# Routed experts on one core: GpSimd's wait for the second scatter moved within a tile, and an expert's weight splits spread over four tiles

## The chip, the cores and the metric

One core of a Trainium2 chip runs the whole kernel. The metric is device time in microseconds (us), the median of several executions; three executions of the kernel before took 6893.57 to 6913.5 us. One execution was also taken with a hardware trace, and all rows below are from that one.

## What is computed

The input is 4096 tokens of width 1024. A quantised attention-like product is added to them first (not touched here). Then comes a mixture of experts, of which this is the part that matters:

```python
scores = sigmoid(x @ gate_w)                       # 32 experts in 4 groups
# the two best groups are masked off, then the best 6 experts of a token are taken
xs = x_exp[argsort(selected_experts)]              # 4096 * 6 rows, sorted by expert
g = ragged_dot(xs, w_gate, group_sizes)            # 1024 -> 704
u = ragged_dot(xs, w_up, group_sizes)              # 1024 -> 704
d = ragged_dot(silu(g) * u, w_down, group_sizes)   # 704 -> 1024
expert_out = sum(d * weights)                      # back to the rows of the tokens
shared = silu(x @ sw_gate) * (x @ sw_up) @ sw_down
out = x + expert_out + shared
```

Weights and rows are float32. The kernel splits each into a high and a low float16 half and makes three products (high by high, high by low, low by high).

## The kernel before

The attention, the shared expert and the routing take the first two thousand microseconds. The rest is the routed stage, which the change touches: 200 tiles of 128 rows in two lanes of 64. Tiles follow the list of rows sorted by expert; a lane belongs to one expert, so a tile at a border can serve two. Two experts' split weights lie in the two buffers of `wts`. Every engine runs its own program and they meet in semaphores. `n` counts tiles and `N_R` is the first routed one; `r` is the same count from zero.

**TensorE (PE).** For tile n: wait until the tile's weights are ready (`weights_ready`) and its first transposed half of the rows has landed (`xh_in[0]`); make the gate and up product `gate_up(n)` (into `ps_gu`, which ScalarE must have emptied of the tile before); in its middle say `xh_used` and wait for the second half `xh_in[1]`; then wait for the transposed hidden rows of the tile before (`ht_in`) and make `down(n - 1)` (into `ps_d`). Both are recorded at line 989.

**ScalarE (ACT).** For tile n: after `xh_used` issue the transposing DMA `turn_x(n + 1, 0)` of the next tile's rows (line 1290, needs its gather landed), after `gate_up(n)` the second one; then silu (1294), the up half to `hid` (1328, `take_up`), then the float16 high half of GpSimd's product (1300), then the transposing DMA `turn_h(n)` (1308, needs `down(n - 1)` done); then `evict_weighted(n - 1)` (1324), which copies `ps_d` to `dout` and so waits until both scatters of the tile before that have landed (`y_out`).

**GpSimd (POOL).** For tile n: wait until both scatters of the tile n - 2 have landed; `list_y` (716) computes the rows that tile n - 1 goes to, one index list for each lane; `hidden(n)` (734) multiplies silu by up; `low_of_hidden(n)` (738, 739) takes the low half; `gather_x(n + 2)` copies an index list (707) and gathers rows from HBM by an indirect DMA (710); `add_y` issues the indirect, accumulating DMA of lane 0 of tile n - 1 into the output (727, after the evict), waits until that has landed, and issues the one of lane 1.

**VectorE (DVE).** In the routed stage it only splits weights: `split_piece` waits for a staged float32 piece, writes the high half (1662) and then the low half (1664). An expert has 14 pieces: eight of gate and up (1408 columns), six of down (1024 columns). The loop waits until all tiles of an expert are done (`done_tab` against `down_done`), splits all 14 pieces of the expert two further on into the buffer that came free, and says `weights_ready`. It does so for 30 experts.

**SyncE (SP).** It loads the pieces in order into four staging places, each as soon as the piece four before it has been split (`conv_done`). So four pieces are always loaded ahead, and the other loads go at the pace of the splits.

Of the kernel before, what the change touches and what calls it, by code (L numbers as in the profile page):

```python
# [24 lines left out]
I32 = mybir.dt.int32  # L25
U32 = mybir.dt.uint32
ALU = mybir.AluOpType
ACT = mybir.ActivationFunctionType
AX = mybir.AxisListType
ds = bass.ds  # L30
# [3 lines left out]
E, TOPK, GROUPS, TOPG = 32, 6, 4, 2  # L34
# [9 lines left out]
LANES = 2  # L44
# [19 lines left out]
CHUNKS = KH + KM  # L64
STAGES = 4
BUF_UNIT = 64

FP8_MAX, ACT_EPS, W_EPS, LN_EPS = 448.0, 1e-4, 1e-6, 1e-5
EXP_MASK = 0x7F800000
# [32 lines left out]
def build(nc, x, ctx_in, gate_w, w_gate, w_up, w_down, sw_gate, sw_up, sw_down, out):  # L102
# [10 lines left out]
    with ExitStack() as stack:  # L113
        def sb(name, shape, dt):
            return stack.enter_context(nc.sbuf_tensor(name, shape, dt))
# [4 lines left out]
        def sem(name):  # L120
            return stack.enter_context(nc.semaphore(name))
# [43 lines left out]
        lanes_e, ends, first_slot = (sb(n, [P, E], F32) for n in ("lanes_e", "ends", "first_slot"))  # L165
        ends_t = sb("ends_t", [1, E], F32)
# [3 lines left out]
        tile_tab = sb("tile_tab", [1, SLOT_TILES + 1], I32)  # L170

        done_tab = sb("done_tab", [1, E], I32)
        count_tab = sb("count_tab", [1, 2], I32)


# [37 lines left out]
        def s_down_weights(half, k, at=0, end=H):  # L213
# [88 lines left out]
        hid_done, hid_high, hid_low, ht_in, down_done, d_free, d_out = (sem(n) for n in (  # L302
            "hid_done", "hid_high", "hid_low", "ht_in", "down_done", "d_free", "d_out"))

        act_turn, dve_turn, pool_turn = (sem(n) for n in ("act_turn", "dve_turn", "pool_turn"))
# [11 lines left out]
        N_R = 2 * TT  # L317
        N_ALL = N_R + FULL
        N_MAX = N_R + SLOT_TILES
# [22 lines left out]
        def cast_of(o, c):  # L342

            return c + 1 if o == HALF_B else CHUNKS_B + piece(o, c) - chunks_before[SECOND] + 1
# [5 lines left out]
        def stage_of(o, c):  # L350

            return piece(o, c) % STAGES

        def landed(o, c):

            return sum(48 if g < KH else 32 for g in range(piece(o, c) + 1) if g % STAGES == stage_of(o, c))
# [174 lines left out]
        def _(pool):  # L531
# [170 lines left out]
            def gather_x(n, free):  # L702
                r = n - N_R
                if free:
                    for h in range(2):
                        pool.wait_ge(xh_in[h], n * 16 - N_R * 16)
                g.tensor_copy(x_now[:, :], lists[:, ds(r, 1), 0:1].rearrange("p a c -> p (a c)")).then_inc(x_index, 1)  # L707
                pool.wait_ge(x_index, r + 1)
                pool.sem_inc(pool_turn, 1)
                g.indirect_dma_start(out=xin[:, :, :].rearrange("p a d -> p (a d)"), out_offset=None, in_=rows_x,  # L710
                                     in_offset=bass.IndirectOffsetOnAxis(ap=x_now[:, 0:1], axis=0),
                                     bounds_check=T - 1, oob_is_err=False).then_inc(xin_in, 16)

            def list_y(r):

                g.tensor_tensor(y_now[:, :], lists[:, ds(r, 1), 0:1].rearrange("p a c -> p (a c)").to_broadcast([P, LANES]),  # L716
                                other_lane[:, :], ALU.add).then_inc(y_index, 1)

            def add_y(r, lane):

                if lane == 0:
                    pool.wait_ge(y_index, r + 1)
                    pool.wait_ge(d_free, r + (TT + 2))
                else:
                    pool.wait_ge(y_out, r * LANES * 16 + lane * 16)
                pool.sem_inc(pool_turn, 1)
                g.indirect_dma_start(out=o_rows, out_offset=bass.IndirectOffsetOnAxis(ap=y_now[:, lane:lane + 1], axis=0),  # L727
                                     in_=dout[:, :], in_offset=None, bounds_check=T - 1,
                                     oob_is_err=False, compute_op=ALU.add).then_inc(y_out, 16)

            def hidden(n):
                pool.wait_ge(up_done, n - (N_R - 1))
                pool.wait_ge(silu_done, n + 1)
                g.tensor_tensor(hid_flat[:, 0:M], hid_flat[:, 0:M], sil_flat[:, 0:M], ALU.mult).then_inc(hid_done, 1)  # L734

            def low_of_hidden(n):
                pool.wait_ge(hid_high, n + 1)
                g.tensor_tensor(hid_hl[:, M:M + M_LAST], hid_flat[:, K_LAST:M], hid_hl[:, K_LAST:M], ALU.subtract)
                g.tensor_tensor(hid_hl[:, M + M_LAST:], hid_flat[:, 0:K_LAST], hid_hl[:, 0:K_LAST],  # L739
                                ALU.subtract).then_inc(hid_low, 1)  # L740

            def tile(n, second=False):

                if not second:
                    pool.wait_ge(y_out, n * LANES * 16 - (N_R + 1) * LANES * 16)
                list_y(n - (N_R + 1))
                hidden(n)
                low_of_hidden(n)
                gather_x(n + 2, free=True)
                add_y(n - (N_R + 1), 0)  # L750
                add_y(n - (N_R + 1), 1)

# [13 lines left out]
            with pool.Fori(N_R + 2, N_ALL) as n:  # L766
                tile(n)
            with pool.Fori(N_ALL, N_MAX) as n:
                with pool.If(n < n_tiles):
                    tile(n)  # L770
# [9 lines left out]
        def _(pe):  # L780
# [275 lines left out]
            def entry_of(n):  # L1056

                entry = pe.value_load(tile_tab[0:1, ds(n - N_R, 1)], min_val=1, max_val=16 * BUF_UNIT - 1)
                bits = [(entry >> (6 + i)) & 1 for i in range(2 * LANES)]
                return entry & (BUF_UNIT - 1), bits[:LANES], bits[LANES:]  # L1060

# [364 lines left out]
        def _(dve):  # L1426
            v = nc.vector
# [210 lines left out]
            def hidden(n, m, up):  # L1638
                dve.wait_ge(silu_done, n + 1)
                v.scalar_tensor_tensor(out=hid_flat[:, 0:m], in0=up, scalar=HSCALE / WSCALE, in1=sil_flat[:, 0:m],  # L1640
                                       op0=ALU.mult, op1=ALU.mult).then_inc(hid_done, 1)

            def low_of_hidden(n, m):
                dve.wait_ge(hid_high, n + 1)
                v.tensor_tensor(hid_hl[:, m:2 * m], hid_flat[:, 0:m], hid_hl[:, 0:m], ALU.subtract).then_inc(hid_low, 1)
# [9 lines left out]
            def split_piece(o, c, buf, pair=0, m=M):  # L1655

                cols, at = (2 * m, c * 2 * m) if c < KH else (H, KH * 2 * m + (c - KH) * H)
                st = stage_of(o, c)
                raw = stage[:, st, 0:cols]
                high, low = (wts[:, buf, half, at:at + cols] for half in range(2))  # L1660
                dve.wait_ge(stage_in[st], pair * PAIR_LANDED + landed(o, c))
                v.tensor_scalar(high, raw, WSCALE, 1.0, ALU.mult, ALU.mult).then_inc(cast_done, 1)  # L1662
                dve.wait_ge(cast_done, pair * PAIR + cast_of(o, c))
                v.scalar_tensor_tensor(out=low, in0=raw, scalar=WSCALE, in1=high, op0=ALU.mult,  # L1664
                                       op1=ALU.subtract).then_inc(conv_done, 1)
# [9 lines left out]
            def routing():  # L1675

                step = Chain(dve, route_step, 0)
# [5 lines left out]
                for d in range(1, GROUPS):  # L1683
                    n = GROUPS - d
# [70 lines left out]
                for k in range(TOPK):  # L1755
# [9 lines left out]
                                            in1=top_idx[:, :, :], op0=ALU.mult, op1=ALU.add))  # L1765
# [15 lines left out]
                step(v.tensor_scalar(ends_t[0:1, :], ends_t[0:1, :], 0.5 - 0.5 / LANES, 2.0 ** 23, ALU.add, ALU.add))  # L1781
                step(v.tensor_scalar(ends_t[0:1, :], ends_t[0:1, :], -2.0 ** 23, float(N_R), ALU.add, ALU.add))
                v.tensor_copy(done_tab[0:1, :], ends_t[0:1, :])
                v.tensor_copy(count_tab[0:1, 0:1], ends_t[0:1, E - 1:E])
                v.tensor_scalar(count_tab[0:1, 1:2], ends_t[0:1, E - 1:E], -(N_R + 1.0), None, ALU.add)
                for lane in range(LANES):
# [2 lines left out]
                for lane in range(LANES):  # L1789
# [4 lines left out]
                                            op1=ALU.add))  # L1794
                step(v.scalar_tensor_tensor(out=tile_tab[0:1, 0:SLOT_TILES], in0=buf_tab[0], scalar=BUF_UNIT,
                                            in1=ready_tab[LANES - 1], op0=ALU.mult, op1=ALU.add))
                step(v.scalar_tensor_tensor(out=tile_tab[0:1, 1:], in0=buf_tab[0], scalar=4 * BUF_UNIT,
                                            in1=tile_tab[0:1, 1:], op0=ALU.mult, op1=ALU.add))
# [49 lines left out]
            with dve.Fori(0, E // 2 - 1) as q:  # L1848
                for u in range(2):
                    done = dve.value_load(done_tab[0:1, ds(q * 2 + u, 1)], min_val=1, max_val=N_MAX)  # L1850
                    dve.wait_ge(down_done, done)
                    dve.sem_inc(dve_turn, 1)
                    for c in range(CHUNKS):
                        split_piece(EVEN + u, c, u, q)
                    dve.wait_ge(conv_done, q * PAIR + chunks_before[EVEN + u] + CHUNKS)
                    dve.sem_inc(weights_ready, 1)
# [22 lines left out]
```

## Time and profile before

| what | value |
|---|---|
| median of 3 executions | 6900.41 us (6893.57 to 6913.5) |
| the profiled execution's own time | 6897.7 us |
| its span, first to last instruction | 6896.1 us |
| mean granted TensorE clock | 0.971 |
| busy in the span: PE, POOL, DVE, ACT | 91%, 36%, 28%, 19% |
| HBM read and written | 509.45 MB and 310.81 MB |

The routed stage takes the span from about 2006 us on. Its average shares tell little: tiles in which DVE splits weights and tiles in which it doesn't look different, and are read apart.

### The profile page before, as it was taken

The numbers are of one execution on the slowest core, as the hardware profiler recorded it, in microseconds if no ns is written. First come the engines' busy times: TensorE is split into PE (matmuls) and PEld (weight loads), VectorE is DVE, ScalarE is ACT, GpSimd is POOL, SyncE is SP. The second block draws the span as 40 slices with busy tenths as digits, with TensorE's granted clock in tenths as the row PEclk, the third lists the DMA queues.
The fourth block names the chain that finished last, engine by engine and source line by source line (L and its number), as shares of the span: only waits on it lengthen the run. The fifth ranks groups of instructions, "written<-read, shape, count | busy, mean of one in ns | idle before, by whom it ended". The sixth has DMA issues, their size and how long they took to land.

```text
span 6896.1 us, 146321 instructions
## 1 busy us (share of the span) xinstructions
PE 6283.2 (91%) x52518; PEld 3492.5 (51%) x52519; DVE 1945.2 (28%) x2647; ACT 1301.5 (19%) x1944; POOL 2498.5 (36%) x2118
## 2 busy tenths in 40 slices
PE   3999899999999899999998999999899999989987
PEld 1555544455555555555554555555455555555554
DVE  7887342111121212212232112122222121232120
ACT  3766511100001111111111111111111111111111
POOL 4444507530003333333343333333333333333333
PEclk9999999999999999999999999999999999999998
DMA  2555544444346666666666666666766666666653
GB/s 89 165 164 176 165 99 106 111 122 125 99 121 132 139 133 129 129 128 132 132 158 146 131 131 128 132 130 144 143 137 141 135 129 131 139 153 145 132 116 65
DMA packets 1094939, 907.72 MB, mean 132 GB/s; under 512 B 872672, under 2 KB 874976, under 8 KB 1094880
## 3 DMA queue, kind: packets, MB, share of 16 engines
q1 hardware_dynamic: 177920, 437.42, 20.7%
q10 hardware_dynamic: 814912, 234.19, 19.2%
q0 software_dynamic: 102048, 235.35, 17.8%
q8 instruction: 34, 0.56, 0.0%
q14 instruction: 25, 0.20, 0.0%
HBM read 509.45 MB, written 310.81 MB: 119 GB/s over the span
## 4 chain that ended last, share of the span: by engine, by line
DMA 42%; PE 17%; issue 14%; POOL 13%; ACT 4%; ACTq 4%; DVE 4%; POOLq 1%; SPq 0%; DVEq 0%
DMA out<-dout,y_now 40%; PE ps_gu L794 10%; PE ps_d L794 6%; POOL hid L734 5%; POOL hid_hl L739 4%; ACTq L1308 3%; ACT dout L1324 2%; DMA wts<-in_ctx 1%; POOL list_rows L677 1%; PE ps_gu L989 1%; ACT wts L1178 1%; POOL x_now L707 1%; PE ps_d L989 1%; POOL xin L710 0%; DMA rows_x<-dout 0%
## 5 line engine op out<-in xcount | busy, mean ns | idle before, releaser
L989 PE MATMUL ps_gu<-wts,xT 128*64 (+2 forms) x28800 | 2942.8, 366 | 216.6 <-DMA xT<-xin 193.3
L989 PEld LDWEIGHTS ps_gu<-wts,xT 128*64 128x64 f16 x28800 | 1706.0, 111 | 1446.4 <-issue 326.0
L989 PE MATMUL ps_d<-wts,hT 128*64 (+1 forms) x13600 | 1553.8, 388 | 191.8 <-DMA hT<-hid_hl 150.1
L1662 DVE TENSOR_SCALAR wts<-stage 128x1408 f16<-128x1408 f32 (+2 forms) x447 | 384.3, 860 | 3510.4 <-PE ps_d L989 3239.8
L989 PEld LDWEIGHTS ps_d<-wts,hT 128*64 128x64 f16 x13600 | 815.7, 112 | 897.0 <-issue 277.7
L727 POOL DMA_INDIRECT out<-dout,y_now x400 | 679.6, 1699 | 1426.1 <-DMA out<-dout,y_now 1131.4
L794 PE MATMUL ps_gu<-wts,xT 128*128 128x512 f16 (+1 forms) x5328 | 937.9, 337 | 16.6 <-ACT s_out L1222 7.1
L1664 DVE SCALAR_TENSOR_TENSOR wts<-stage,wts 128x1408 f16<-128x1408 f32 (+2 forms) x447 | 746.0, 1669 | 15.4
L794 PEld LDWEIGHTS ps_gu<-wts,xT 128*128 128x128 f16 x5328 | 521.9, 98 | 419.7 <-issue 11.2
L1294 ACT ACTIVATE sil<-ps_gu 128x704 f32<-128x704 f32 (+2 forms) x264 | 193.1, 731 | 2391.1 <-issue 1657.2
L1300 ACT ACTIVATE hid_hl<-hid 128x704 f16<-128x704 f32 (+2 forms) x264 | 201.7, 764 | 1824.5 <-POOL hid L734 1763.9
L716 POOL TENSOR_TENSOR y_now<-lists,other_lane 128x2 int32<-128x2 int32 x200 | 53.8, 269 | 1214.9 <-DMA out<-dout,y_now 1198.0
L794 PE MATMUL ps_d<-wts,hT 128*128 128x512 f16 x1728 | 385.1, 380 | 11.7 <-ACT dout L1314 11.7
L1324 ACT ACTIVATE dout<-ps_d,lists 128x1024 f32<-128x1024 f32 x200 | 222.9, 1114 | 794.0 <-issue 766.6
L734 POOL TENSOR_TENSOR hid<-hid,sil 128x704 f32<-128x704 f32 x200 | 356.4, 1782 | 42.7 <-ACT hid L1328 42.7
L794 PE MATMUL ps_d<-wts,xin 128*128 128x512 f16 x1536 | 351.6, 383 | 14.4 <-issue 11.4
L710 POOL DMA_INDIRECT xin<-rows_x,x_now x202 | 262.9, 1301 | 205.2 <-POOL x_now L707 179.3
L739 POOL TENSOR_TENSOR hid_hl<-hid,hid_hl 128x640 f16<-128x640 f32 x200 | 305.3, 1527 | 0.0
L794 PEld LDWEIGHTS ps_d<-wts,hT 128*128 128x128 f16 x1728 | 168.8, 98 | 215.2 <-issue 17.9
L1640 DVE SCALAR_TENSOR_TENSOR hid<-ps_gu,sil 128x512 f32<-128x512 f32 (+1 forms) x64 | 48.5, 758 | 740.5 <-ACT sil L1294 740.5
L794 PEld LDWEIGHTS ps_d<-wts,xin 128*128 128x128 f16 x1536 | 150.0, 99 | 186.2 <-issue 19.3
L707 POOL COPY x_now<-lists 128x1 int32 (+1 forms) x202 | 90.4, 448 | 399.7 <-DMA xT<-xin 399.4
(175 smaller groups left out, 2713.7 us busy)
## 6 DMA issues: line engine op xcount, KB each, us to landing
stage<-in_L_ffn_w_down SPq DMA_DIRECT2D x384, 256.0 KB, 7.6
stage<-in_L_ffn_w_gate SPq DMA_DIRECT2D x256, 352.0 KB, 3.7
stage<-in_L_ffn_w_up SPq DMA_DIRECT2D x256, 352.0 KB, 4.5
wts<-in_x SPq DMA_DIRECT2D x64, 512.0 KB, 4.2
rows_x<-wts SPq DMA_DIRECT2D x64, 512.0 KB, 3.5
xT<-cols_x ACTq DMA_DIRECT2D x63, 512.0 KB, 3.8
wts<-in_ctx SPq DMA_DIRECT2D x32, 512.0 KB, 4.0
cols_x<-xT SPq DMA_DIRECT2D x32, 512.0 KB, 4.0
```

Of the source, the lines that this page charges most:

```text
L710: g.indirect_dma_start(out=xin[:, :, :].rearrange("p a d -> p (a d)"), out_offset=None, in_=rows_x, in_offset=bass.IndirectOffsetOnAxis(ap ...
L727: g.indirect_dma_start(out=o_rows, out_offset=bass.IndirectOffsetOnAxis(ap=y_now[:, lane:lane + 1], axis=0), in_=dout[:, :], in_offset=Non ...
L734: g.tensor_tensor(hid_flat[:, 0:M], hid_flat[:, 0:M], sil_flat[:, 0:M], ALU.mult).then_inc(hid_done, 1)
L739: g.tensor_tensor(hid_hl[:, M + M_LAST:], hid_flat[:, 0:K_LAST], hid_hl[:, 0:K_LAST], ALU.subtract).then_inc(hid_low, 1)
L794: ins = nc.tensor.matmul(dst[c], left, right[c], start=(first and a == 0), stop=(last and a == 2))
L989: return nc.tensor.matmul(dst[at:end], left[:, at:end], right, start=start, stop=stop, tile_position=(0, at))
L1294: a.activation(sil_flat[:, 0:m], ps[:, 0:m], ACT.Silu, scale=1.0 / WSCALE).then_inc(silu_done, 1)
L1300: a.activation(hid_hl[:, 0:m], hid_flat[:, 0:m], ACT.Copy).then_inc(hid_high, 1)
L1308: act.dma_start_transpose(to, hid_hl[:, 0:2 * m]).then_inc(ht_in, 16)
L1324: a.activation(dout[:, :], ps_d_flat, ACT.Copy, scale=lists[:, ds(r, 1), 1:2].rearrange("p a c -> p (a c)").bitcast(F32)).then_inc(d_free, 1)
L1662: v.tensor_scalar(high, raw, WSCALE, 1.0, ALU.mult, ALU.mult).then_inc(cast_done, 1)
L1664: v.scalar_tensor_tensor(out=low, in0=raw, scalar=WSCALE, in1=high, op0=ALU.mult, op1=ALU.subtract).then_inc(conv_done, 1)
```

## The change

There are two parts. On GpSimd the wait for both scatters of tile n - 2, and `list_y`, stand after the product, the low half and the gather of tile n, in place of ahead of them. On VectorE the 14 pieces of an expert are no longer split in one go: before pieces 4, 7 and 10 it loads a number from a new table and waits until that many tiles are done: one, two and three tiles beyond the point at which the expert's buffer came free, but never later than one tile short of the first tile that needs the weights (the `min`). The table is made once, beside the other tables of the routing.

```diff
+PACE_AT = (4, 7, 10)
...
+        pace_tab = sb("pace_tab", [1, len(PACE_AT), E], I32)
...
             def tile(n, second=False):
 
+                hidden(n)
+                low_of_hidden(n)
+                gather_x(n + 2, free=True)
                 if not second:
                     pool.wait_ge(y_out, n * LANES * 16 - (N_R + 1) * LANES * 16)
                 list_y(n - (N_R + 1))
-                hidden(n)
-                low_of_hidden(n)
-                gather_x(n + 2, free=True)
                 add_y(n - (N_R + 1), 0)
                 add_y(n - (N_R + 1), 1)
...
                 v.tensor_copy(done_tab[0:1, :], ends_t[0:1, :])
+
+                step(v.tensor_scalar(lanes_e[0:1, :], ends[0:1, :], 1.0 / LANES, 0.5 / LANES - 0.5, ALU.mult, ALU.add))
+                step(v.tensor_scalar(lanes_e[0:1, :], lanes_e[0:1, :], 2.0 ** 23, N_R - 1 - 2.0 ** 23, ALU.add, ALU.add))
+                for j in range(len(PACE_AT)):
+                    v.scalar_tensor_tensor(out=pace_tab[0:1, j, 0:E - 1], in0=ends_t[0:1, 0:E - 1], scalar=j + 1.0,
+                                           in1=lanes_e[0:1, 1:E], op0=ALU.add, op1=ALU.min)
...
                     for c in range(CHUNKS):
+                        if c in PACE_AT:
+                            j = PACE_AT.index(c)
+                            paced = dve.value_load(pace_tab[0:1, j:j + 1, ds(q * 2 + u, 1)].rearrange("p a c -> p (a c)"),
+                                                   min_val=1, max_val=N_MAX)
+                            dve.wait_ge(down_done, paced)
+                            dve.sem_inc(dve_turn, 1)
                         split_piece(EVEN + u, c, u, q)
```

## Rows read from the trace of the kernel before

**Rows 1.** Costliest groups: busy us, mean ns of one, idle before and its releaser.

```profile
L989 PE MATMUL ps_gu<-wts,xT 128*64 (+2 forms) x28800 | 2942.8, 366 | 216.6 <-DMA xT<-xin 193.3
L989 PE MATMUL ps_d<-wts,hT 128*64 (+1 forms) x13600 | 1553.8, 388 | 191.8 <-DMA hT<-hid_hl 150.1
L1662 DVE TENSOR_SCALAR wts<-stage 128x1408 f16<-128x1408 f32 (+2 forms) x447 | 384.3, 860 | 3510.4 <-PE ps_d L989 3239.8
L1664 DVE SCALAR_TENSOR_TENSOR wts<-stage,wts 128x1408 f16<-128x1408 f32 (+2 forms) x447 | 746.0, 1669 | 15.4
```

**Rows 2.** Who waited for whom: us in total, times, longest.

```profile
POOL y_now L716 <- DMA out<-dout,y_now: 1198.0, 198, 16.0
```

**Rows 3.** Timeline of PE: gate and up of the fourth and the two-hundredth routed tile.

```profile
2113.47 14.43 PE L989 MATMUL ps_gu<-wts,xT 128*64 x144
...
6821.49 14.45 PE L989 MATMUL ps_gu<-wts,xT 128*64 x144
```

**Rows 4.** Timeline of a tile without splits: start, us, instruction, idle before.

```profile
4008.69 0.75 ACT L1328 ACTIVATE hid<-ps_gu 128x704 f32<-128x704 f32 x1
4008.96 1.58 POOL L727 DMA_INDIRECT out<-dout,y_now  x1 [5.30 <-DMA out<-dout,y_now]
...
4010.76 14.45 PE L989 MATMUL ps_gu<-wts,xT 128*64 x144
4015.33 0.19 POOL L716 TENSOR_TENSOR y_now<-lists,other_lane 128x2 int32<-128x2 int32 x1 [4.79 <-DMA out<-dout,y_now]
4015.51 1.67 POOL L734 TENSOR_TENSOR hid<-hid,sil 128x704 f32<-128x704 f32 x1
...
4019.92 1.41 ACTq L1308 DMA_TRANSPOSE hT<-hid_hl  x1
...
4021.63 1.11 ACT L1324 ACTIVATE dout<-ps_d,lists 128x1024 f32<-128x1024 f32 x1 [3.55 <-issue]
...
4025.04 7.51 PE L989 MATMUL ps_d<-wts,hT 128*64 x68
...
4032.51 14.45 PE L989 MATMUL ps_gu<-wts,xT 128*64 x144
```

**Rows 5.** Timeline of the first tile with splits, a little later.

```profile
4054.28 14.45 PE L989 MATMUL ps_gu<-wts,xT 128*64 x144
4054.53 0.89 DVE L1662 TENSOR_SCALAR wts<-stage 128x1408 f16<-128x1408 f32 x1 [123.37 <-PE ps_d L989]
...
4059.56 2.33 POOL L734 TENSOR_TENSOR hid<-hid,sil 128x704 f32<-128x704 f32 x1
...
4070.76 2.67 POOL L727 DMA_INDIRECT out<-dout,y_now  x1 [0.31 <-issue]
...
4070.86 9.22 PE L989 MATMUL ps_d<-wts,hT 128*64 x68 [2.14 <-DMA hT<-hid_hl]
...
4082.41 14.45 PE L989 MATMUL ps_gu<-wts,xT 128*64 x144 [2.32 <-DMA xT<-xin]
```

**Rows 6.** Stretches without and with splits: PE, PEld, DVE, ACT, POOL busy, clock, DMA, GB/s.

```profile
4000.00:4054.00 54.00, 54.00 (x528) 30.93 (x524) 0.00 (x0) 9.13 (x11) 19.19 (x19) 1.00 0.52 97
4054.00:4100.00 46.00, 38.39 (x360) 21.55 (x356) 34.31 (x28) 5.22 (x6) 20.17 (x16) 0.96 0.94 248
```

**Rows 7.** Load queue from 2200 to 6700 us (packets, MB, share); landings of line 1290.

```profile
q1 hardware_dynamic: 115968, 264.56, 20.7%
...
DMA to landing us min/median/max: 3.0/4.4/21.8
```

**Rows 8.** Timeline of DVE: first, last but one and last of 30 bursts of splits.

```profile
2200.56 1.15 DVE L1662 TENSOR_SCALAR wts<-stage 128x1408 f16<-128x1408 f32 x1 [128.73 <-PE ps_d L989]
...
6457.52 0.90 DVE L1662 TENSOR_SCALAR wts<-stage 128x1408 f16<-128x1408 f32 x1 [104.75 <-PE ps_d L989]
...
6582.44 0.90 DVE L1662 TENSOR_SCALAR wts<-stage 128x1408 f16<-128x1408 f32 x1 [81.03 <-PE ps_d L989]
```

**Rows 9.** The line that makes the last table beside the new one.

```profile
L1782 DVE TENSOR_SCALAR ends_t<-ends_t x1: 170/170/170, 1052.3 to 1052.3; 1x32 f32<-1x32 f32 x1
```

## The prediction

> **What bounds the kernel now.** I read the costliest groups first. The reader sees that the routed stage belongs to TensorE: its two groups on line 989 hold 2942.8 + 1553.8 = 4496.6 us of matmul, with 216.6 + 191.8 = 408.4 us of idle time in front of them, most of it ended by the transposing DMAs of the rows and of the hidden rows [rows 1]. So the gain can only come out of that idle time and of what it does to the clock.
>
> Next comes the size of the loss. From the fourth to the two-hundredth gate and up there are 196 tiles in 6821.49 - 2113.47 = 4708.0 us, 24.0 us each [rows 3]. A tile without splits takes 4032.51 - 4010.76 = 21.75 us, with PE never idle [rows 4]. 196 of these would be 4263 us, so 445 us are lost. (A quiet tile that is 0.1 us shorter than this one would make it 20 us more.) There are 30 bursts of splits between 2200.56 and 6582.44 us [rows 8], and the loss sits there: 14.8 us for each. The rows of a burst show how: its first tile takes 4082.41 - 4054.28 = 28.13 us, 6.4 over the quiet one. PE waits 2.14 us for the hidden rows, 2.32 us for the next tile's rows, and `down` takes 9.22 us in place of 7.51 [rows 4, 5]. The granted clock of that stretch is 0.96 against 1.00, so part of it ran at 1.2 in place of 2.4 GHz after the idle time [rows 6].
>
> Last, why the DMAs come late. There are two reasons, one for each part of the change. (a) In every tile GpSimd stands idle before `list_y`, 1198.0 us over 198 tiles, for the second scatter [rows 2]. In the quiet tile the up half is ready at 4008.69 + 0.75 = 4009.44, but the product starts at 4015.51 [rows 4]. `hT` is then issued at 4019.92 and needed at 4025.04: 5.1 us for issue and landing, which just does. Anything that stretches this chain shows on PE. (b) In a burst it is stretched: the product takes 2.33 us in place of 1.67 and a scatter's issue 2.67 in place of 1.58 [rows 4, 5], and the 16 DMA engines are busy 0.94 in place of 0.52 of the time, at 248 in place of 97 GB/s [rows 6]. The transposes of line 1290 usually land in 4.4 us, but up to 21.8 [rows 7].
>
> **The change part by part.**
>
> *The wait.* With the product at 4009.5 to 4010.6 (after the scatter's issue, 4008.96 + 1.58 = 4010.54) it is 5 to 6 us earlier; low half, `hT`, evict, gather and scatters of the tile follow it, as all hang on it in program order. The 5.1 us ahead of `down` become 10 to 11. The wait itself goes behind the gather: `hT`, issued right after the low half, would go at about 4015 and the gather after it, and the second scatter has landed by 4015.33 [rows 4], so the wait costs next to nothing. Queued behind it are `list_y` and the two scatters, and for those ScalarE's evict, which waits for the same scatters anyway. The loop that is left on GpSimd is scatter, landing, scatter, product. GpSimd waits 5.30 us for the first scatter to land [rows 4] and can't take the next product meanwhile; but both scatters move forward with the evict, so in a quiet tile this loop has the 5 to 6 us to spare. In quiet tiles PE does not idle, so there this part is worth nothing; in a burst it covers the 2.14 us of the hidden rows and, as the gather is earlier too, about the 2.32 of the rows.
>
> *The pacing.* A piece costs 0.860 + 1.669 = 2.53 us of DVE [rows 1], 14 pieces at least 35 us, longer than a tile. In fours and threes it is 7.6 to 10.1 us at the start of each of four tiles. The loads follow the splits: all loads of the window hold 20.7% of 4500 us, 931 us, 31 us for each of 30 experts [rows 7]. A quiet tile keeps the engines busy 0.52 x 21.75 = 11.3 us [rows 6]. Before, 31 us of loads fell into some two tiles: 31 + 22.6 = 54 us of work for 43.5, more than there is time for, and that is why the rows' transposes queue. Over four tiles it is 31 + 45 = 76 us for 87. Within these the groups are uneven: the splits of pieces 0 to 3 let pieces 4 to 7 load, and those of 10 to 13 the next expert's first four, all wide ones of 704 KB, some 10 us; the other two groups let three narrow ones load, some 5.5 us. So two of the four tiles are still full (11.3 + 10.1 = 21.4 of 21.75) and two are easy.
>
> What is left in the full tiles has no row. Bounds: nothing, if the 10 to 11 us ahead of `down` hold; 2.14 us in each of the four tiles, as in the first tile of a burst today, where loads have run for just as long [rows 5], if they don't. I take half of 2.14 for one tile an expert, nearer to nothing because the margin doubles: 1.07 x 30 = 32 us; the upper bound is 2.14 x 4 x 30 = 257 us.
>
> *Weights in time.* The last four pieces are let go three tiles after the buffer came free and need up to 4 x 2.53 = 10.1 us. The bursts lie (6582.44 - 2200.56) / 29 = 151 us apart, 136 without their loss, 6.3 tiles: two tiles or more to spare. The shortest gap, 6582.44 - 6457.52 = 125 us, is five tiles [rows 8]; there the last group can meet its need head on. I take 8 us for the whole run (0 to 20).
>
> *Small things.* Three loads of a number and three waits for each expert sit on DVE, idle 3510.4 us before its splits [rows 1]: nothing. The new table's five operations are like the one of 0.170 us at 1052.3 us [rows 9], some 950 us before the first routed tile: nothing, and at most 2 us without that cover. The start (three tiles, with a burst of its own that isn't paced) and the tail after the last tile I leave as they are; the start could give up to 10 us.
>
> Sum: 445 - 32 - 8 = 405 us. Against the profiled execution's own 6897.7 that is 6493; the median of the runs shown is 6900.4, 2.7 above, so 6495.
>
> **A rule against it.** The row: while DVE splits, the product takes 2.33 in place of 1.67 us and a scatter's issue 2.67 in place of 1.58, 0.7 and 1.1 us more [rows 4, 5]; for six instructions of GpSimd a tile that is at most 6.6 us, about what the moved wait frees. The Trainium skill, "SBUF — State Buffer", section "SBUF: two separate sides", states that VectorE and GpSimd share a port pair as an exclusive lock, and that whichever starts second waits for the other's whole instruction. By that rule spreading the splits spreads the blocking over twice as many tiles; the second rival below is what it would make of this kernel, and the rows (0.7 to 1.1 us, not a whole split) agree with it only in part.
>
> **The rivals.**
>
> *The loads still crowd out the transposes.* Two tiles of four are full by my own sum, and a share of engines says nothing of which queue is served first. For it: landings of up to 21.8 us [rows 7]. Against it: the first tile of a burst, with 10 us of loads in it, loses 6.4 us and not more, without the earlier product. At the upper bound, 257 + 8 us of the 445 stay: 180 us gained, 6718. Chance 0.17, for 6570 to 6730.
>
> *GpSimd is blocked in four tiles in place of two: slower.* If each of GpSimd's six instructions of a tile waited for a whole low half, 1.669 us [rows 1], the chain would be 10.0 us longer, 3.9 more than the 6.1 freed at best (4015.51 - 4009.44 [rows 4]), and with 30 x 4 paced tiles that is 468 us: 6493 + 468 = 6961. It decides from 6.1 + 405 / 120 = 9.5 us a tile on, where the gain of the sum is used up. Against it: the 0.7 to 1.1 us of today, and that a group lasts at most 10 us, so that not all six can fall into it. Chance 0.06.
>
> *It does nothing.* If the loss came from the bytes of an expert, however spread, the 445 us would stay and the time with them, 6897. Against it: quiet tiles lose nothing at 0.52 busy. Chance 0.03.
>
> **How the numbers follow.** The forecast has 0.70, for 6420 (445 us and the start's 10 saved is 6443, less 20 for the measure of the quiet tile) to 6570; the rest, 0.04, is for other mixtures above it. The range 6420 to 6640 takes in the forecast and some half of the first rival, and leaves out about 0.17. A difference of 0.3% (21 us) is what a measurement can tell from no change. Faster 0.91, the same 0.03, slower 0.06.
>
> **What would show it.** Idle before `list_y` falls from 1198 to under 200 us and the product follows the up half within 2 us. The idle time of the two groups of line 989 falls from 408 to under 100 us; a tile without splits stays at 21.6 to 21.75. DVE has four groups of splits an expert, each under 11 us, and waits for `down` before three more of them. DMA in the four tiles is 0.75 to 0.95 busy. I would be wrong if PE waited for `weights_ready` at many borders, if `xT` or `hT` stayed late in the tiles with wide loads, or if the scatters' loop held the evict or the product.

## The result, and the profile after

The changed kernel takes 6444.93 us (6433.57 to 6451.97, 4 runs) against 6896.99 (6891.48 to 6913.5, 4 runs) of the kernel before in the same series: a ratio of 0.9329, with a 95% interval of 0.931 to 0.9348. 452 us were gained where 405 were forecast; 6495 was forecast, 50 us too slow. The profiled execution has a span of 6448.8 us.

The lines that matter here stand two lower in the changed kernel: 989 of [rows 1] is 991 here, 727 is 729 and 1662 is 1664. The costliest groups after (busy us, mean ns of one, idle before and its releaser):

```profile
L991 PE MATMUL ps_gu<-wts,xT 128*64 (+2 forms) x28800 | 2891.1, 362 | 31.4 <-DMA xT<-xin 24.9
...
L991 PE MATMUL ps_d<-wts,hT 128*64 (+1 forms) x13600 | 1509.5, 380 | 38.9 <-issue 38.9
...
L736 POOL TENSOR_TENSOR hid<-hid,sil 128x704 f32<-128x704 f32 x200 | 372.6, 1863 | 470.7 <-ACT hid L1330 470.6
```

TensorE's idle time before the two groups fell from 408.4 us [rows 1] to 70.3, and their busy time from 4496.6 to 4400.6 us, as less of it ran at the lower clock (the mean granted clock went from 0.971 to 0.99). GpSimd's product now waits for ScalarE's up half, which it needs, and no longer for a scatter: its idle time before `list_y`, of which 1198.0 us went to the second scatter [rows 2], is 18.8 us.

The chain of work says the same in one line. Before the change, the share of the span that its chain spent in DMA was 42%, nearly all of it the scatters (40%); after, TensorE has 82%. The first line is before, the second after:

```profile
DMA 42%; PE 17%; issue 14%; POOL 13%; ACT 4%; ACTq 4%; DVE 4%; POOLq 1%; SPq 0%; DVEq 0%
PE 82%; DMA 5%; issue 4%; DVE 4%; POOL 2%; ACT 2%; ACTq 1%; DVEq 0%; SPq 0%; POOLq 0%
```

A tile in which splits begin, by the timeline (start, us, instruction, idle before), beside [rows 5]:

```profile
2195.68 0.75 ACT L1330 ACTIVATE hid<-ps_gu 128x704 f32<-128x704 f32 x1
...
2196.60 1.67 POOL L736 TENSOR_TENSOR hid<-hid,sil 128x704 f32<-128x704 f32 x1 [4.77 <-ACT hid L1330]
...
2200.52 14.43 PE L991 MATMUL ps_gu<-wts,xT 128*64 x144
...
2200.93 0.89 DVE L1664 TENSOR_SCALAR wts<-stage 128x1408 f16<-128x1408 f32 x1 [122.89 <-PE ps_d L991]
2201.01 1.42 ACTq L1310 DMA_TRANSPOSE hT<-hid_hl  x1
...
2207.02 2.88 POOL L729 DMA_INDIRECT out<-dout,y_now  x1 [1.03 <-issue]
...
2214.78 7.51 PE L991 MATMUL ps_d<-wts,hT 128*64 x68
...
2222.12 14.43 PE L991 MATMUL ps_gu<-wts,xT 128*64 x144
```

The product starts 0.17 us after the up half ends (2196.43), where it was 6.1 us behind [rows 4]. `hT` is issued 13.8 us before `down` begins, where it was 5.1. The scatter's issue still takes 2.88 us beside the splits, but nothing waits for it in time: the tile takes 2222.12 - 2200.52 = 21.60 us, as a quiet one.

The four tiles of that expert, and what follows, in windows (busy us of PE, PEld, DVE, ACT and POOL, granted clock, DMA share, GB/s), beside [rows 6]:

```profile
2200.00:2222.00 22.00, 22.00 (x220) 12.70 (x216) 9.81 (x8) 3.31 (x4) 12.39 (x9) 1.00 0.91 204
2222.00:2244.00 22.00, 22.00 (x220) 12.79 (x218) 7.38 (x6) 3.31 (x4) 12.08 (x9) 1.00 0.75 164
2244.00:2266.00 22.00, 22.00 (x220) 12.79 (x218) 6.62 (x7) 3.31 (x4) 10.92 (x10) 1.00 0.71 160
2266.00:2287.00 21.00, 21.00 (x210) 12.17 (x208) 7.04 (x8) 3.31 (x4) 9.42 (x7) 1.00 0.91 218
2287.00:2330.00 43.00, 43.00 (x426) 25.00 (x424) 0.00 (x0) 6.62 (x8) 16.07 (x17) 1.00 0.51 91
```

The prediction had two full tiles and two easy ones: they are the first and the last (0.91) and the two between (0.75, 0.71; the last is just under the 0.75 to 0.95 that it gave). TensorE is busy throughout, at the full clock.

The stretch of [rows 3] after the change:

```profile
2113.83 14.44 PE L991 MATMUL ps_gu<-wts,xT 128*64 x144
...
6374.25 14.45 PE L991 MATMUL ps_gu<-wts,xT 128*64 x144
```

It is 4260.4 us, 447.6 shorter than before. The other 4 us or so of the gain lie at the start of the routed stage, by one trace each: from its first gate and up to the fifth it took 107.1 us before and 102.7 after.

### The profile page after: what moved, and what is told of

It reads as the page before. It is cut to its first block, busy times and chain, and to the rows that moved or that the text cites. A ratio compares the mean times of both kernels' runs of the same rounds, so it can differ in the third digit from the quotient of the medians.

```text
span 6448.8 us, 146776 instructions
## 1 busy us (share of the span) xinstructions
PE 6175.2 (96%) x52518; PEld 3480.8 (54%) x52519; DVE 1865.8 (29%) x2652; ACT 1301.5 (20%) x1944; POOL 2617.6 (41%) x2118
## 4 chain that ended last, share of the span: by engine, by line
PE 82%; DMA 5%; issue 4%; DVE 4%; POOL 2%; ACT 2%; ACTq 1%; DVEq 0%; SPq 0%; POOLq 0%
PE ps_gu L991 43%; PE ps_d L991 21%; PE ps_gu L796 11%; PE ps_d L796 6%; DMA xT<-xin 3%; POOL list_rows L679 1%; DMA wts<-in_ctx 1%; ACT wts L1180 1%; ACTq L1217 0%; DVE amax L1445 0%; DVE xin L1469 0%; DVE wts L1548 0%; ACT L1200 0%; POOL wts L579 0%; DMA rows_x<-dout 0%
## 5 line engine op out<-in xcount | busy, mean ns | idle before, releaser
L991 PE MATMUL ps_gu<-wts,xT 128*64 (+2 forms) x28800 | 2891.1, 362 | 31.4 <-DMA xT<-xin 24.9
L991 PE MATMUL ps_d<-wts,hT 128*64 (+1 forms) x13600 | 1509.5, 380 | 38.9 <-issue 38.9
L729 POOL DMA_INDIRECT out<-dout,y_now x400 | 725.1, 1813 | 1602.9 <-DMA out<-dout,y_now 1331.5
L1664 DVE TENSOR_SCALAR wts<-stage 128x1408 f16<-128x1408 f32 (+2 forms) x447 | 386.2, 864 | 3184.8 <-PE ps_d L991 3172.6
L1666 DVE SCALAR_TENSOR_TENSOR wts<-stage,wts 128x1408 f16<-128x1408 f32 (+2 forms) x447 | 658.1, 1472 | 15.4
L736 POOL TENSOR_TENSOR hid<-hid,sil 128x704 f32<-128x704 f32 x200 | 372.6, 1863 | 470.7 <-ACT hid L1330 470.6
L712 POOL DMA_INDIRECT xin<-rows_x,x_now x202 | 292.5, 1448 | 206.3 <-POOL x_now L709 139.4
L679 POOL DMA_INDIRECT list_rows<-pairs,slot x192 | 200.8, 1046 | 62.9 <-issue 61.4
```

The lines of the kernel that those rows point to most:

```text
L679: g.indirect_dma_start(out=list_rows, out_offset=bass.IndirectOffsetOnAxis(ap=slot[:, t, k:k + 1], axis=0), in_=pairs[:, t, k, :], in_offs ...
L991: return nc.tensor.matmul(dst[at:end], left[:, at:end], right, start=start, stop=stop, tile_position=(0, at))
```

## The experiments

All but the last two answer one question: which of the two parts did it, and what was the loss made of? Each was timed against the kernel before in its own series, which took 6909.36 us in the first series, 6852.27 in the second and 6865.56 in the third (first: `wait_only` to `few_splits`; second: `wait_few_loads` to `pace_even`; third: the last pair). So across series ratios are to be compared and not times, and even ratios only roughly: the changed kernel's own came out as 0.9329 and, in the third series, 0.9399. The stretch is the finer measure, 4260.4 and 4265.2 us in its two traces.

One measure serves for all: the time from the fifth routed tile's gate and up to the last one's, as in [rows 3], less 195 quiet tiles. The quiet tile is taken from the run that lost nothing (`wait_few_loads`, below): 4220.1 / 195 = 21.64 us.

| kernel | ratio to before (95%) | stretch, us | loss, us |
|---|---|---|---|
| before | 1 | 4708.0 | 488 |
| changed | 0.9329 (0.931 to 0.9348) | 4260.4 | 41 |
| wait_only | 0.9944 (0.9924 to 0.9964) | 4676.8 | 457 |
| pace_only | 0.9655 (0.9636 to 0.9675) | 4476.8 | 257 |
| few_loads | 0.959 (0.9568 to 0.9612) | 4431.2 | 211 |
| few_splits | 1.029 (1.0272 to 1.0307) | 4934.0 | 714 |
| wait_few_loads | 0.9346 (0.9329 to 0.9363) | 4220.1 | 0 |
| pace_two | 1.007 (1.0047 to 1.0092) | 4723.6 | 504 |
| pace_second | 0.9396 (0.9375 to 0.9416) | 4265.8 | 46 |
| pace_even | 0.9382 (0.9365 to 0.9399) | 4230.4 | 11 |

**The wait alone.** GpSimd as in the changed kernel, VectorE as before:

```diff
+                hidden(n)
+                low_of_hidden(n)
+                gather_x(n + 2, free=True)
                 if not second:
                     pool.wait_ge(y_out, n * LANES * 16 - (N_R + 1) * LANES * 16)
                 list_y(n - (N_R + 1))
-                hidden(n)
-                low_of_hidden(n)
-                gather_x(n + 2, free=True)
```

> GpSimd's wait moved, the 14 splits still in one go. Theory 1 (each part pays for a different wait: the earlier product covers the late hidden rows, the pacing the rows' transposes that queue behind the loads): the hidden rows are no longer late in a burst's first tile, but the rows of the next tile still are, as 31 us of loads still fall into two tiles; about half of the 450 us stays, 6650 to 6750 us. Rival A (the loads are all of it): little changes, 6850 or more. Rival B (the late product is all of it): 6450 to 6480 us, and the pacing adds nothing.

6871.37 us, 38 gained; theory 1 had 160 to 260 for it. The waits (total us, times, longest) show where the rest went:

```profile
POOL x_now L707 <- DMA xT<-xin: 749.9, 48, 395.4
ACT dout L1324 <- DMA out<-dout,y_now: 381.8, 45, 17.0
PE ps_gu L989 <- DMA xT<-xin: 295.4, 53, 9.5
PE ps_d L989 <- DMA hT<-hid_hl: 21.2, 7, 3.8
```

The hidden rows are in time: 21.2 us, where it was 150.1 [rows 1]. But the rows' transposes (`xT`) are later than before, 295.4 us against 193.3, and two new waits stand in front of other things: GpSimd's gather waits for the transposes of the tile before (48 times; one of these, 395 us ahead of the routed stage, is in the kernel before too, so some 350 us are new), and ScalarE's evict for the scatters (45 times). In a burst the removed wait came back in another place. Rival B falls, and so does the half that theory 1 gave this part by itself.

**The pacing alone.** VectorE as in the changed kernel, GpSimd as before (the diff of the change without its middle part).

> The splits in four groups, GpSimd's wait where it was. Theory 1: the rows' transposes are in time, but the hidden rows, issued 5.1 us ahead of their use, are late by up to 2.1 us in the tiles with splits: 100 to 260 us of the loss stay, 6550 to 6700 us. Rival A (the loads are all of it): 6450 to 6480 us. Rival B (the late product is all of it): four tiles an expert stall like the first tile of a burst, 6.4 us each, and it is slower than the kernel before, above 6950 us.

6673.52 us, 236 gained, in theory 1's bounds. The waits are the mirror image:

```profile
POOL y_now L718 <- DMA out<-dout,y_now: 975.5, 198, 22.0
PE ps_d L991 <- DMA hT<-hid_hl: 124.4, 56, 4.8
PE ps_gu L991 <- DMA xT<-xin: 4.7, 1, 4.7
```

The rows' transposes are in time but for once, and the hidden rows are late 56 times, about twice for each of the 30 experts. So each part removes one wait of TensorE and leaves the other; rival A falls too. 38 + 236 = 274 us of the 452 are had singly, and some 180 only with both.

**Fewer bytes.** The kernel before, with 16 of 128 partitions loaded for all but the last of an expert's 14 pieces (that one is still loaded whole), so that 1536 of an expert's 8704 KB are loaded; the rest of the staging keeps old data:

```diff
-                sp.dma_start(stage[:, st, 0:m], gate[c * P:(c + 1) * P, :]).then_inc(stage_in[st], 16)
+                n = P // 8 if o >= EVEN else P
+                sp.dma_start(stage[0:n, st, 0:m], gate[c * P:c * P + n, :]).then_inc(stage_in[st], 16)
```

and the same for `up` and `down`.

> The kernel before, but of the pieces of the last 30 experts only 16 of 128 partitions are loaded (the rest of the staging keeps old data), so an eighth of the bytes; all splits stay, in one go. Theory 1 (the 16 DMA engines are too full in a burst): most of the loss goes, what is left is GpSimd's stretched chain in two tiles, 2 to 4 us a burst: 6480 to 6560 us. Rival C (VectorE's splits hold up GpSimd, and that is the loss): little changes, above 6800 us.

6621.79 us, 288 gained, some 60 us above the range that theory 1 gave. 211 of 488 us of loss stay with 18% of the bytes. So the loads are more than half of it, and GpSimd's chain, stretched by the splits and with no room, is a good part of its own: rival C is wrong as the whole, but not as a share. That it is the splits that slow GpSimd, and not the loads, is seen in its product: 1.78 us by the mean before and here, 1.68 in `few_splits`, the next run.

**Fewer columns split.** The kernel before with all loads, but 64 columns of each piece split:

```diff
                 cols, at = (2 * m, c * 2 * m) if c < KH else (H, KH * 2 * m + (c - KH) * H)
+                cols = 64 if o >= EVEN else cols
```

> The kernel before with all loads, but of each piece of the last 30 experts only 64 columns are split (the other weights in the buffers stay those of earlier experts). Theory 1: the loads are no longer spaced by the splits and come one right behind the other, 31 us for an expert, so the transposes still queue: at least half of the loss stays, 6600 to 6900 us. Rival C (VectorE's splits hold up GpSimd): the loss goes, 6450 to 6520 us.

7113 us, 204 slower than before, where theory 1 had expected it the same or up to some 300 us faster. A piece's splits now take 0.4 us, and the loads come one right behind the other. The timeline of one burst:

```profile
4149.22 1.29 ACTq L1308 DMA_TRANSPOSE hT<-hid_hl  x1
...
4152.88 1.60 POOL L727 DMA_INDIRECT out<-dout,y_now  x1 [1.59 <-ACT dout L1324]
...
4162.40 10.32 PE L989 MATMUL ps_d<-wts,hT 128*64 x68 [7.77 <-DMA hT<-hid_hl]
...
4166.32 1.58 POOL L727 DMA_INDIRECT out<-dout,y_now  x1 [11.84 <-DMA out<-dout,y_now]
```

GpSimd is not slowed at all (1.60 and 1.58 us an issue), but `hT`, issued at 4149.22, holds `down` until 4162.40, 13 us, and a scatter takes 11.84 us of waiting in place of 5.30 [rows 4]. Rival C expected the loss to vanish. So the slow splits of the kernel before had been the brake on the loads.

**Both: moved wait and fewer bytes.** The splits are in one burst of 35 us.

> GpSimd's wait moved, all 14 splits in one go, and of the pieces of the last 30 experts only 16 of 128 partitions loaded (the rest of the staging keeps old data). Theory 1, as it stands after the first runs (the pacing is worth something only because the loads follow the splits; the moved wait only because it gives the hidden rows room): the loss goes as in the changed kernel, 6430 to 6480 us, though VectorE splits 35 us in one go beside GpSimd. Rival C (the spacing of the splits themselves matters to GpSimd): 6520 us or more.

6405.28 us, a ratio of 0.9346, like the changed kernel's. (Its series was the quicker one, hence a time below the 6430 expected.) Its TensorE waits for nothing in the stretch:

```profile
L991 PE MATMUL ps_gu<-wts,xT 128*64 (+2 forms) x28800 | 2887.3, 361 | 3.0 <-issue 3.0
L991 PE MATMUL ps_d<-wts,hT 128*64 (+1 forms) x13600 | 1505.9, 380 | 33.5 <-issue 33.5
```

(The 33.5 us are the start and the last tile.) VectorE's burst beside GpSimd costs nothing once the product comes early. So the pacing is worth something only because the loads follow the splits; that the splits themselves are spread is worth nothing. This also gives the measure of a tile used above:

```profile
2104.70 14.44 PE L991 MATMUL ps_gu<-wts,xT 128*64 x144
...
6324.78 14.45 PE L991 MATMUL ps_gu<-wts,xT 128*64 x144
```

**Two groups.** The changed kernel with `PACE_AT = (7,)`.

> The changed kernel with one pause in place of three, before piece 7, so two groups of seven over two tiles. Theory 1: the loads fill the engines for two tiles as without a pause (31 + 22.6 us of work for 43.5), but the middle gives a break; the rows' transposes are late again in part: 6600 to 6750 us. Rival D (any pause will do): 6440 to 6480 us.

6895.76 us, a ratio of 1.007: slower than the kernel before, and all 452 us gone. Groups of seven let go seven loads each, 4 of 704 KB and 3 of 512 KB, half of an expert's 31 us; with a quiet tile's 11.3 that is 26.8 us of work for 21.75. In such a tile the engines are more than full, and the transposes queue (a window over one of these, and the waits; the DMA share, 1.15 here, adds up the time of packets and can pass 1):

```profile
2224.00:2260.00 36.00, 22.12 (x216) 12.52 (x212) 13.77 (x14) 3.31 (x4) 9.47 (x9) 0.87 1.15 197
```

```profile
PE ps_gu L991 <- DMA xT<-xin: 358.8, 52, 13.9
```

Theory 1 expected 6600 to 6750, that is, some use of the pause; there was none. By this, what decides is whether a tile's loads fit beside its own DMAs, and not that there is a pause. Why it is slower than `wait_only`, with no pause at all, was not settled.

**The start, and the size of the first group.** The last column of the new table is unused; here it holds the pauses of the second expert, whose burst lies in the first routed tiles (`pace_second`):

```diff
+                for j in range(len(PACE_AT)):
+                    v.tensor_scalar(pace_tab[0:1, j, E - 1:E], lanes_e[0:1, 0:1], float(N_R + j + 1), None, ALU.min)
...
             for c in range(CHUNKS):
+                if c in PACE_AT:
+                    paced = dve.value_load(pace_tab[0:1, PACE_AT.index(c), E - 1:E], min_val=1, max_val=N_MAX)
+                    dve.wait_ge(down_done, paced)
+                    dve.sem_inc(dve_turn, 1)
                 split_piece(SECOND, c, 1)
```

> The changed kernel with the second expert's splits paced as well (the burst at the start of the routed stage), by the last column of the same table. Theory 1: the first three tiles lose some 15 us more than a quiet tile needs, of which the pacing gives back up to 15: 6425 to 6445 us. Rival E (the start's loss is the first pass through the loops' code and the change of stage): no change against the changed kernel, 6435 to 6452 us.

and the same with the pauses before pieces 3, 6 and 10 (`pace_even`), so that the first group lets three wide loads go:

> The kernel with the second expert paced too, and the pauses before pieces 3, 6 and 10, so that the first group lets three wide pieces load and not four. Theory 1: the 25 us in which the rows' transposes are late, in the tile after the first group, shrink to under 10: 10 to 20 us faster than with pauses at 4, 7 and 10. Rival: the last group, four wide loads, takes its place, and the time is the same within 10 us.

6445.49 and 6430.97 us in one series. The first tells nothing by its time: the loss in the stretch is 46 us as against 41, and its start (first to fifth gate and up) is shorter by some 6 us, 96.4 against 102.7. The second loses 11 us, 35 fewer than the first, and gains 15 by the medians: the direction and about the size that theory 1 gave. So the pair of it and the changed kernel was run again, on one chip:

> The changed kernel itself, on the same chip as the next one: 0.933 of the kernel before, as measured.

> The kernel with the second expert paced and pauses before pieces 3, 6 and 10, beside the changed kernel on one chip. By the loss that its trace shows in the routed stage (9 us against 39), and by 5 us at the start, it should be 20 to 40 us faster, 0.3 to 0.6%; if the first group's four wide loads don't matter, no more than 5 us.

6451.26 us (6446.8 to 6457.84) and 6423.25 us (6417.04 to 6427.42), 5 runs each: 28 us, 0.43%, with no overlap; ratios to before of 0.9399 (0.9377 to 0.942) and 0.9358 (0.9336 to 0.9379). The idle time before TensorE's gate and up, of the two profiles in that order:

```profile
L991 PE MATMUL ps_gu<-wts,xT 128*64 (+2 forms) x28800 | 2894.2, 362 | 36.0 <-DMA xT<-xin 32.5
```

```profile
L991 PE MATMUL ps_gu<-wts,xT 128*64 (+2 forms) x28800 | 2887.6, 361 | 8.5 <-DMA xT<-xin 5.0
```

This version beats both kernels. It was not run without the second expert's pauses, but `pace_second` and it differ in the groups alone, by 15 us in the medians and 35 in the stretch: most is the groups' size, and some 5 us by the traces is the second expert's pauses.

## Why the prediction was right, and where it was off

*Where the loss lay and what bounds the kernel*: right. Nothing but TensorE's own work is left of the stretch, apart from 41 us.

*The size of the loss*: the term that was mis-sized. The prediction had 445 us. It counted 196 tiles in a stretch that holds 195, as the row of 2113.47 us is the fifth routed tile's and not the fourth's (the four ahead of it start at 2006.35, 2027.31, 2058.10 and 2089.15); that hid 22 us. And the quiet tile it took, 21.75 us, is one of the longer ones; at 21.64 the loss grows by another 21, which the prediction had named as possible. 488 us it was. The gain was put 47 us too low (405 against 452), and 43 of these come from these two, some 4 from the start.

*What is left*: 32 + 8 = 40 us forecast, 41 measured, but not of the parts as named, so that the two sums agree is luck. It sits in the rows' transposes (24.9 us of waiting, 17 times), not in the hidden rows; these were allowed half of 2.14 us a burst and are not late at all. Nor was TensorE kept waiting for weights, for which 8 us were put down. The prediction did name the tiles with wide loads as the place, and `pace_even` confirms that: one wide load fewer in the first group and the wait shrinks from 32.5 to 5.0 us.

*The moved wait*: the step that it "covers" the 2.14 us of the hidden rows holds by `wait_only` (150.1 to 21.2 us). The step that it covers "about the 2.32 of the rows" too, as the gather is earlier, failed: with the loads in one burst those waits grew from 193.3 to 295.4 us. The gather is not earlier there, since it has to wait for the transposes of the tile before (some 350 us), which the loads hold up. That the wait "costs next to nothing" in its new place is right for the changed kernel: the evict waits 75.5 us in all for scatters, against 381.8 without the pacing.

*The pacing*: right, and its reason as well, by the sum of bytes: four tiles with 76 us of DMA work in 87. `pace_two` is the counter-check, with 53.6 in 43.5.

*Three loads of a number and the table*: nothing, as said; VectorE still stands idle 3184.8 us before its splits.

*The rivals.* The loads hardly crowd out the transposes over four tiles (24.9 us), but do over two (358.8 us in `pace_two`). GpSimd is slowed in four tiles in place of two, as the second rival had it: its busy time was 2276.5 us in `few_splits`, 2498.5 before and 2617.6 after. Beside the splits it so lost some 341 us after the change, 2.8 us for each of 120 paced tiles, far from the 9.5 from which it would have decided, and no wait of TensorE for the hidden rows came of it. The rule behind that rival is the Trainium skill's, "SBUF — State Buffer", section "SBUF: two separate sides": the port pair that some of VectorE's instructions share with GpSimd is an exclusive lock, and the one that comes second is blocked. The rows agree that GpSimd is held up (2.88 us for an issue beside full splits, 1.60 beside short ones), if by less than one low half of the splits. `few_loads` shows what this did to a chain without room, and `wait_few_loads` that it is free once there is room.

## What to carry to other kernels

When a burst of background loads makes latency-bound transfers late, compare for each stretch the DMA work, own and background, with the time of the stretch; spread the background until it fits in every single stretch, since a pause that leaves one over-full gave nothing here. A wait taken off a chain is worth only what the next one on it allows: moving GpSimd's wait gave 38 us alone and some 180 more once the loads were spread, so two such edits should be tried together before either is dropped. And an engine that seems merely slow may be the brake that keeps a queue short: with quicker splits the kernel lost 204 us.

## What the runs showed of the hardware

With loads in flight without a break (`few_splits`), one transposing DMA (`hT`, which lands 3.5 us after its issue by the median before the change) took 13 us, and an accumulating scatter was waited for 11.84 us in place of 5.30, though neither shares a queue with the loads: ScalarE and GpSimd issue them, and SyncE the loads. The loads' own median landings grew as well, from 3.6 to 6.3 us for the gate's, in part behind one another. The Trainium skill, "DMA: Bandwidth & Descriptors", section "Queues, rings and completion order", states that each engine takes turns between its queues a packet at a time; the rows agree in kind: nothing is shut out, but all three get slower together. The kernel before took 6852 to 6909 us in different series, 0.8% apart, more than the 0.3 to 0.5% by which its runs in one series differ, and the changed kernel's two ratios lie 0.7% apart; effects of that size can only be told within a series.
